# A decoder of two layers: ScalarE's copy of the turned inverse sums moved between two groups of exponentials, VectorE's scaling of q and product of places moved behind one clipping

**Trace summary.** How to read it: one execution, slowest core, us unless ns; L and a number is a source line. 1 busy time by engine, 2 the same in 40 slices (tenths; PEclk the granted TensorE clock), 3 DMA queues, 4 the chain that set the end, 5 groups by cost and what they waited for, 6 DMA issues and landing times.

```text
span 1936.7 us, 48526 instructions
## 1 busy us (share of the span) xinstructions
PE 1689.0 (87%) x13333; PEld 1354.4 (70%) x13334; DVE 1472.4 (76%) x4549; ACT 1249.1 (64%) x4727; POOL 963.6 (50%) x1754
## 2 busy tenths in 40 slices
PE   6999999999999577898998898898899898499890
PEld 5888888888887465666776766776766676366660
DVE  3677777777776426899989999999999998566665
ACT  4666666666665135888888888888888887222224
POOL 2234343434333325565665666666666554256664
PEclk9999999999999588999999999999999999699995
DMA  5310000000000114000000000000000000011114
GB/s 125 97 61 14 13 15 10 15 10 15 10 15 6 47 38 141 11 11 17 15 9 16 15 9 16 15 12 13 15 13 12 13 9 6 24 44 49 49 47 135
DMA packets 76592, 58.38 MB, mean 30 GB/s; under 512 B 20928, under 2 KB 68192, under 8 KB 76256
## 3 DMA queue, kind: packets, MB, share of 16 engines
q1 hardware_dynamic: 67168, 39.79, 7.5%
q0 software_dynamic: 8448, 17.35, 3.9%
q10 hardware_dynamic: 896, 0.26, 0.1%
HBM read 35.83 MB, written 19.44 MB: 29 GB/s over the span
## 4 chain that ended last, share of the span: by engine, by line
PE 30%; DVE 15%; issue 8%; ACT 5%; DVEq 1%; POOL 1%; DMA 0%; SPq 0%; ACTq 0%; POOLq 0%
PE bank L1819 7%; PE bank L2050 6%; PE bank L2235 3%; PE bank L2247 3%; DVE probs L1492 3%; ACT probs L996 3%; PE bank L2093 3%; DVE probs L1506 3%; PE bank L2107 2%; PE bank L2124 1%; PE bank L2135 1%; PE bank L2071 1%; DVE place L1602 1%; DVE pT L1135 1%; DVE a_wp L1453 1%
## 5 line engine op out<-in xcount | busy, mean ns | idle before, releaser
L996 ACT ACTIVATE probs<-probs,neg_top 128x130 f32<-128x130 f32 (+1 forms) x1024 | 397.5, 403 | 3.8 <-DVE neg_top L1513 2.9
L1819 PE MATMUL bank<-ident,probs 128*128 128x128 f32 x1624 | 240.9, 283 | 59.4 <-DVE null_pT L1135 23.9
L1819 PEld LDWEIGHTS bank<-ident,probs 128*128 128x128 f32 x1624 | 190.8, 146 | 111.8 <-issue 66.3
L996 ACT ACTIVATION_READ_ACCUMULATOR probs<-probs,neg_top 128x1 f32 x1024 | 206.3, 201 | 0.0
L748 POOL TENSOR_TENSOR r_norm<-norm,minus_half 128x32 f32<-128x32 f32 x32 | 173.9, 5436 | 42.3 <-DVE norm L1447 42.3
L1135 DVE COPY pT<-bank 128x512 f32<-128x512 f32 (+2 forms) x272 | 153.3, 564 | 40.7 <-PE bank L1819 39.8
L891 ACT ACTIVATE probs<-bank,neg_top 128x128 f32<-128x128 f32 x512 | 180.4, 384 | 0.0
L879 ACT ACTIVATE pT<-bank 128x512 f32<-128x512 f32 x192 | 114.4, 596 | 83.2 <-PE bank L1819 82.5
L1819 PE MATMUL bank<-ident,o 128*128 128x128 f32 x832 | 135.3, 282 | 18.9 <-issue 15.3
L1819 PEld LDWEIGHTS bank<-ident,o 128*128 128x128 f32 x832 | 98.9, 144 | 73.9 <-issue 47.1
L2050 PE MATMUL bank<-d_wkv,xT 128*128 128x512 f32 x256 | 140.7, 633 | 9.5 <-ACT xT L879 9.4
(11 more groups left out here) (349 smaller groups left out, 4873.0 us busy)
## 6 DMA issues: line engine op xcount, KB each, us to landing
f_w<-in_L_ffn_W SPq DMA_DIRECT2D x32, 256.0 KB, 5.3
probs<-lists SPq DMA_DIRECT2D x72, 64.5 KB, 1.8
f_w<-results_of SPq DMA_DIRECT2D x16, 256.0 KB, 4.4
ctx_in<-in_ctx SPq DMA_DIRECT2D x64, 48.0 KB, 1.8
xin<-in_x SPq DMA_DIRECT2D x32, 64.0 KB
rows_in<-t_b SPq DMA_DIRECT2D x1, 2048.0 KB, 9.0
xin<-X SPq DMA_DIRECT2D x32, 64.0 KB
t_b<-in_L_ffn_b SPq DMA_DIRECT2D x1, 2048.0 KB, 9.8
```

What stands on the lines that cost most here:

```text
L996: done = nc.scalar.activation(probs[:, unit % 2, k, first:], sims[:, unit % 2, k, first:], ACT.Exp, bias=neg_top[:, unit, k:k + 1], accum_ ...
L1819: return nc.tensor.transpose(out, src, ident[0:k, 0:k])
```

**Timings so far.**

| what | value |
|---|---|
| time, median of 3 | 1942.13 us (1940.04 to 1944.54) |
| the profiled execution: its time, its span | 1939.11 us, 1936.7 us |
| busy: TensorE, VectorE, ScalarE, GpSimd | 1689.0, 1472.4, 1249.1, 963.6 us |
| the stretch 840 to 1650 us: TensorE, VectorE, ScalarE, GpSimd | 725.44, 737.06, 669.44, 495.56 of 810 us |
| chain that ended last: TensorE, VectorE, issue, ScalarE | 30%, 15%, 8%, 5% |

**Reference program.**

```python
# L1 attention: 16 heads of 64, q and k brought to unit length, two null keys, ALiBi bias
xn = (x - mu) * rsqrt(var + 1e-5) * norm_g + norm_b
q = l2norm(xn @ Wq) * q_scale
k = l2norm(concat(null_k, x @ Wk)) * k_scale
out = softmax(8 * q @ k.T + slopes * bias, causal) @ v @ Wout
# L1 cross attention: 16 heads of 8
attn = softmax(clip((query @ Wq + bq) @ (ctx @ Wk + bk).T * 8 ** -0.5, -1e4, 1e4))
x = (attn @ (ctx @ Wv + bv)) @ Wo + bo
# L1 mixture: the two best of 8 experts for each row, softmax over their two scores
scores = x @ Wr + br
```

**Modification.** On ScalarE the copy of the turned inverse sums moves from behind the eight exponentials of unit 0 to between the first four and the last four. On VectorE one clipping of unit 3 comes first, then the scaling of q (`unit_length(h(1), 2)`), then step 2 of the lists (which also holds the small sum that drains the bank `C`), then the other clipping. No instruction is added or removed.

```diff
@@ ScalarE, d_half @@
                 d_exps(h(0), 0, first_four)
+                x_inv_copy(h(-2))
                 d_exps(h(0), 0, last_four)
-                x_inv_copy(h(-2))
                 raw(h(1), 2)
@@ VectorE, d_half @@
                 list_rows(h(-3), 1)
                 p_copy(h(0), 1)
+                clipped(h(-1), 1, 0)
+                unit_length(h(1), 2)
                 list_rows(h(-3), 2)
-                unit_length(h(1), 2)
-                clipped(h(-1), 1, 0)
                 clipped(h(-1), 1, 1)
                 list_rows(h(-3), 3)
```

**Estimate beforehand.** No engine alone was taken to bound the second loop, but the chain of waits from VectorE to TensorE and back. 1942 - 16 (copy) - 3 (VectorE's order) = 1923, stated as 1924 us; 8 in 10 between 1913 and 1937.

**Outcome.** Faster: a run takes 1.5% less time than it did.

The changed kernel takes 1912.73 us (median of 4 runs, 1911.1 to 1913.92) against 1941.5 us of the kernel before (median of 4 runs, 1940.04 to 1944.54): ratio 0.9849, 95% interval 0.9832 to 0.9866, so 28.8 us less.

A forecast was written before the change was run, and what follows sets the result against it.

The forecast's parts named there:

- moving ScalarE's copy ahead: Second loop: VectorE starts the outputs sooner, 0.5 us gained per half-step, 16 us over 32 half-steps.
- ScalarE's idle time: Second loop, before ScalarE's next copy of q: 1.29 us of slack takes up four exponentials ending about 1.1 us later.
- The feared way to the other side: ScalarE's stall outlasts its slack, exponentials and q's copies come 0.3 us late per half-step, about 1952 us; slower: 0.09.
- VectorE's new order: Second loop: product of places, behind clipping and scaling of q, misses GpSimd's scaling of k; 0.1 us per half-step, 3 us.
- the costs in the new place: VectorE's scaling of q waits some 0.3 us on GpSimd's scaling of k; GpSimd's next work may hold the product again.

**Why the forecast had the direction and mechanism right and the size too small.**

The kernel gained 28.8 us where 18 were forecast. The main cause is that VectorE's fixed order of work, which closes the loop's path together with TensorE, lost two hold-ups in each half-step: 0.55 us of waiting for ScalarE's copy, and 0.34 us in which GpSimd held up its two-operand instructions. A half-step shrank from 28.57 to 27.69 us, and 25.5 of the 25.6 us between the profiled executions lie in this loop.

- **The copy was sized well for an ordinary half-step.** It was forecast that moving ScalarE's copy ahead gains 0.5 us a half-step, 16 us in all: ScalarE, asked after four exponentials instead of eight, would wait nearly 1 us for TensorE's bank, and VectorE would start to multiply the outputs 0.5 us sooner. ScalarE waits 0.88 us, VectorE starts 0.55 us sooner, and in the kernel with this move alone a half-step fell from 28.57 to 28.02 us. The time of that kernel fell by 12.5 us, not by the 16 of the forecast, which had multiplied by all 32 half-steps. In its profiled execution the loop's first two half-steps gained nothing and took 2.7 us longer than before, at a granted clock of 0.81 instead of 0.84 (725 to 780 us), and in the three half-steps in which TensorE's clock fell nothing was gained either: they took 29.8 us, as the slower ones of the kernel before did.
- **ScalarE's idle time did take up the stall.** Before its copy of q it had 1.29 us of idle time and has 0.30 us now. The feared way to the other side, exponentials that come too late, did not come.
- **The step that failed is the size of VectorE's new order, counted as 0.1 us a half-step, 3 us in all.** With this order alone the kernel took 9.1 us less, and an ordinary half-step 0.33 us less. The forecast had read the hold-up rightly (the product of 16 elements ended as GpSimd's scaling of k ended), and had named the costs in the new place. It let them eat nearly everything without adding them up: the scaling of q is held up for 0.20 us, the product is still held until GpSimd's bias ends and takes 0.35 us, so of 0.89 us there remain 0.89 - 0.35 - 0.20 = 0.34 us. That it is GpSimd is shown by two runs: with GpSimd's second scaling cut to one column and no order changed, the product took 0.45 us and ended with GpSimd's next instruction, a half-step fell by the same 0.44 us, and the kernel took 15.3 us less; with only the clipping moved ahead, the product took 0.30 us and the scaling its full speed, for 14.6 us less.
- **A term that was missing altogether: TensorE's clock, which nearly cancelled out in the profiled executions.** In the kernel before, 3 of 23 half-steps took 29.8 us, 1.1 us above their like; there the granted clock was 0.94 over the half-step, after TensorE had waited 0.92 to 0.95 and then 0.76 us for VectorE in short succession. The first of these waits is 0.72 us in the changed kernel, whose 24 half-steps all kept the full clock. Three such half-steps less are 3.3 us gained; the changed kernel gives most of it back in the loop's first two half-steps, which took 2.6 us longer at a granted clock of 0.81 instead of 0.84. The slower half-steps stayed in the kernel that moved only the copy (product still 0.89 us) and were in none of the four kernels with a shorter product. That the shorter wait is what keeps the clock up is not shown: seven more half-steps of the kernel before had a first wait of 0.92 to 0.94 us and kept the full clock, there is one execution of each kernel, and no run changed that wait by itself.

The Trainium skill, page "SBUF — State Buffer", section "Who interferes with whom", states that a VectorE instruction with two SBUF inputs contends with a GpSimd instruction that reads SBUF; the same page of the Trainium skill, section "Summary: rules for kernel authors", states that of the two the second to issue "fully blocks" until the first finishes. The traces here agree: in the changed kernel the product, with two SBUF inputs, ends with GpSimd's bias (1118.79 and 1118.75 us), and the scaling of q, which began 0.33 us before GpSimd's scaling ended (1117.56 and 1117.89 us), takes 0.20 us longer than its 0.68 us; copies and clippings from PSUM keep their 0.68 us beside GpSimd's work. By these sections the held product could have been priced by where GpSimd's instructions end.

By ordinary half-steps the forecast counted 0.5 and 0.1 us and the runs show 0.55 and 0.33 us: 0.28 us too little in each. That accounts for some 8 of the 11 us between 1924 and 1912.73 us (an estimate, with 29 half-steps). What stays open: the gains of the copy alone and VectorE's order alone, 12.5 and 9.1 us, are 7 us under the 28.8 us of both. In the profiled executions the spans fell by 12.7, 11.6 and 25.6 us, so there only 1.3 us are missing, no more than the copy alone failed to gain in its three slower half-steps (3 x 0.55 us). The rest lies between two sets of runs: the kernel before took 1941.5 us in the one and 1938.03 us in the other, and the changed kernel was not run in the second.

**What to carry to other kernels.**

An instruction that takes several times as long as one of its shape should be laid beside GpSimd's timeline: if both read two operands from SBUF and end together, try another order; here a clipping that reads PSUM, put in between, kept its 0.68 us. When instructions are moved past such a hold-up, write down for each where it then starts and what GpSimd runs there, and add up; here the clipping moved ahead, with the product left before the scaling of q, brought 14.6 us, and the full new order of VectorE 9.1 us. The copy and the clipping alone were not run together. A copy that a saturated engine waits for belongs ahead of work that nobody waits for yet, even if its own engine then stalls, as long as that stall is shorter than the idle time behind it.

**What the runs showed of the hardware.**

- A hold-up by the other engine stands in no wait: it is part of the instruction's duration. The product of 16 elements shows 0.89, 0.45, 0.35 or 0.30 us, and 0.17 us at its shortest, by what GpSimd runs beside it; GpSimd's bias shows 0.46 us where it began ahead of VectorE's product, and 0.90 to 0.99 us where VectorE's scaling began ahead of it.
- When the product was released, VectorE's scaling right behind it ran unhindered and GpSimd's bias, due at nearly the same moment, was held up: with only the clipping moved ahead, the scaling began at 1123.30 and took 0.68 us, the bias at 1123.31 and took 0.99 us.
- Small waits of TensorE in short succession (0.95 and 0.76 us) came ahead of a stretch at the lower clock level. The fall followed in 6 of the 20 half-steps that had a first wait of 0.92 to 0.95 us (10 of the kernel before, 10 of the one that moved only the copy). With 0.72 us and less none followed. A half-step with a fall took 29.8 us in either kernel, 1.1 us above its like in the one and 1.65 us in the other.
